# Expert tiles of 128 slots with the rows as the stationary operand, and shared-branch groups moved into the last division's wait

**Trace summary.** The page is one execution under the profiler, slowest core; times in us unless marked ns, Lnnn a source line. Parts: engine busy times, 40 slices in busy tenths (PEclk is TensorE's granted clock), DMA queues, the critical chain, the costliest instruction groups (busy, mean ns, idle before and its releaser), DMA issues.

```text
span 3399.6 us, 53246 instructions; the slowest of 8 cores (3389.9 to 3399.6 us)
## 1 busy us (share of the span) xinstructions
PE 3243.4 (95%) x17031; PEld 1342.5 (39%) x17280; DVE 1287.1 (38%) x1493; ACT 2339.1 (69%) x2399; POOL 596.9 (18%) x846
## 2 busy tenths in 40 slices
PE   7999999999999999999999999999798999999998
PEld 3442222332333333333323333332344777777443
DVE  2331333343444434343433434343564222222343
ACT  1118999999999999999999999999201222222222
POOL 3331101111110101111011100100001333333344
PEclk9999999999999999999999999999899999999999
DMA  6222132233334324234324311132334465656675
GB/s 91 38 38 38 32 62 50 60 77 71 63 69 75 60 62 91 57 63 81 63 58 77 78 43 27 44 72 60 125 112 149 153 205 183 188 152 202 206 240 186
DMA packets 113124, 322.96 MB, mean 95 GB/s; under 512 B 19744, under 2 KB 37408, under 8 KB 101600
## 3 DMA queue, kind: packets, MB, share of 16 engines
q0 software_dynamic: 61856, 193.55, 27.4%
q1 hardware_dynamic: 51008, 125.98, 10.7%
HBM read 439.29 MB, written 117.18 MB: 164 GB/s over the span
## 4 chain that ended last, share of the span: by engine, by line
PE 89%; issue 3%; ACT 3%; DVE 2%; DMA 1%; POOL 1%; another core or an unknown queue 0%; ACTq 0%; DVEq 0%; POOLq 0%
PE psS L368 20%; PE psA L381 19%; PE psA L383 12%; PE psS L627 5%; PE psS L632 5%; PE psS L569 3%; PE psMV L350 3%; PE psS L574 3%; ACT pt L709 3%; PE psMV L646 2%; PE psA L646 2%; PE psMV L393 2%; PE psS L323 2%; PE psS L338 1%; PE psS L609 1%
## 5 line engine op out<-in xcount | busy, mean ns | idle before, releaser
L709 ACT ACTIVATE pt<-psS,biasb 128x1024 bf16<-128x1024 f32 x2048 | 2074.1, 1164 | 51.9 <-PE psS L370 44.5
L368 PE MATMUL psS<-qs,kt 64*128 64x512 bf16 x2048 | 779.2, 381 | 57.7 <-ACT pt L709 1.6
L381 PE MATMUL psA<-pt,va 128*65 128x512 bf16 x2048 | 828.4, 405 | 2.8 <-DVE astg L823 2.4
L370 PE MATMUL psS<-qs,kt 64*128 64x512 bf16 x2048 | 792.6, 387 | 0.0
L383 PE MATMUL psA<-pt,va 128*65 128x512 bf16 x2048 | 776.8, 379 | 0.0
L368 PEld LDWEIGHTS psS<-qs,kt 64*128 64x128 bf16 x2048 | 189.4, 93 | 877.5 <-issue 870.5
L720 ACT ACTIVATE ss<-psS 128x512 bf16<-128x512 f32 x158 | 94.2, 597 | 588.5 <-PE psS L632 346.7
L829 DVE RECIPROCAL dn<-dn 64x512 f32<-64x512 f32 x128 | 427.6, 3341 | 5.1 <-DMA dn<-sums 5.1
L381 PEld LDWEIGHTS psA<-pt,va 128*65 128x65 bf16 x2048 | 220.9, 108 | 475.8 <-issue 475.8
L1249 POOL TENSOR_TENSOR sq<-qs 128x512 bf16<-128x512 bf16 x64 | 76.1, 1189 | 939.1 <-DVE qs L806 939.1
L383 PEld LDWEIGHTS psA<-pt,va 128*65 128x65 bf16 x2048 | 227.4, 111 | 0.0
(11 more groups left out here) (205 smaller groups left out, 2967.2 us busy)
## 6 DMA issues: line engine op xcount, KB each, us to landing
moegu<-moew POOLq DMA_DIRECT2D x32, 1024.0 KB, 9.8
ysd<-yst SPq DMA_DIRECT2D x94, 256.0 KB
dn<-sums SPq DMA_DIRECT2D x64, 256.0 KB, 3.5
moedn<-moew POOLq DMA_DIRECT2D x16, 1024.0 KB, 9.7
wq<-wqi POOLq DMA_DIRECT2D x63, 256.0 KB, 4.1
xt<-xti POOLq DMA_DIRECT2D x15, 1024.0 KB, 14.4
rr<-xrow SPq DMA_DIRECT2D x28, 512.0 KB, 4.0
out<-rcf SPq DMA_DIRECT2D x24, 512.0 KB, 4.3
```

Of the source, the lines that this page charges most:

```text
L368: pe.matmul(psS[m % 2][:, 0:QT], kt[0:64, k:k + 128], qs[0:64, q:q + QT], start=True, stop=True)
L370: pe.matmul(psS[m % 2][:, QT:E2], kt[64:128, k:k + 128], qs[64:128, q:q + QT], start=True, stop=True).then_inc(*sig("S", m))
L381: pe.matmul(psA[0:65, 0:QT], va[:, v:v + 65], pt[:, o:o + QT], start=(j == 0), stop=(j == NJ - 1))
L709: ac.activation(pt[:, o:o + E2], psS[m % 2][:, :], AF.Exp, bias=biasb[:, n % 4:n % 4 + 1], scale=0.125).then_inc(*sig("E", m))
```

**Starting point.**

| what | value |
| --- | --- |
| median of 3 runs | 3401.36 us (3399.98 to 3575.63) |
| profiled execution, its own time | 3401.17 us |
| its span on the slowest core (4) | 3399.6 us (the cores: 3389.9 to 3399.6) |
| PE busy | 3243.4 us, 95% |
| ACT, DVE, POOL busy | 69%, 38%, 18% |
| chain that ended last, by engine | PE 89%, issue 3%, ACT 3%, DVE 2%, DMA 1%, POOL 1% |
| granted TensorE clock, mean of the core | 0.989 |
| window 2380 to 2480 us | PE busy 72.81 of 100 us, granted clock 0.84 |
| window 2660 to 2760 us | PE busy 99.53 of 100 us, DMA share 0.58, 191 GB/s |

**Computes.**

```python
x = layernorm(x + attention(x))            # 16 heads of 64, two sequences of 2048 per core, bo added
x = layernorm(x + ffn(x))

def ffn(x):                                # T = 4096 tokens, D = 1024, 16 experts, top 2, F = 512, FS = 1024
    shared = silu(x @ Sg) * (x @ Su) @ Sd
    probs = softmax(x @ Wr)
    topk_p, topk_i = top_k(probs, 2)
    cw = zeros(T, 16).add(topk_p at topk_i)
    routed = sum over e of  (silu(x @ Wg[e]) * (x @ Wu[e]) @ Wd[e]) * cw[:, e]
    return routed + shared
```

**Modification.**

- The tile size TS goes from 256 to 128 slots, so the number of tiles NRT goes from 47 to 79, in three runs of 27, 27 and 25.
- Gate and up are each made by 8 matmuls of 512 columns, with the transposed rows stationary and the weights moving. The product has slots on the partitions, so it is transposed by 4 matmuls before down, and VectorE copies it out of PSUM. Down is 8 matmuls of 512 columns. A tile is 24 matmuls of 512 columns and 12 transposes.
- ScalarE copies all transposed rows of a tile; the two halves of the result are copied by ScalarE and VectorE. Gathered rows have four buffers, results four.
- Groups 0 to 3 of the shared branch's tile 0 are issued around block 27's turn and ahead of the last four blocks' projection. The ranks come behind the down part of shared tile 0. The matmuls that turn slots into tokens come behind groups (2, 6) and (3, 5) and no longer behind (2, 1) and (3, 1).
- The diagonal matrices, made in one piece ahead of the first tile before, are made two to a tile in the first 32 tiles.
- The first load of expert weights waits for the last of those slot matmuls; tiles 4 and 5 of the transposed rows are loaded one tile later.

```diff
-TS = 256
+TS = 128
+RUN = (NRT + 2) // 3
+TILES = [RUN * s + r for r in range(RUN) for s in range(3) if RUN * s + r < NRT]
+PREV = [max([j for j in range(i) if TILES[j] // RUN == TILES[i] // RUN], default=None) for i in range(NRT)]
...
+            def rt_turn(i):
+                pe.wait_ge(*at("xsr%d" % (i % 4), i))
+                if i == 0:
+                    claim("psMV")
+                else:
+                    pe.wait_ge(*at("xa", i - 1))
+                pb = M.bitcast(BF16)
+                for c in range(NCH):
+                    x = (i % 4) * 1024 + c * 128
+                    tr = pe.transpose(pb[:, c * TS:(c + 1) * TS], xsr[:, x:x + 128], cid[:, :])
+                tr.then_inc(*sig("tt", i))
+
+            def rt_gate(i):
+                b = gu_bank(("r", i, 0))
+                pe.wait_ge(*at("wt%d" % (TILES[i] // RUN), i))
+                pe.wait_ge(*at("xa", i))
+                claim(b.name)
+                for kc in range(NCH):
+                    x = ((i % 2) * NCH + kc) * TS
+                    mm = pe.matmul(b[:, 0:QT], xrt[:, x:x + TS], wg(i, kc), start=(kc == 0), stop=(kc == NCH - 1))
+                mm.then_inc(*sig("gt", i))
+
+            def rt_up(i):
+                b = gu_bank(("r", i, 0))
+                for kc in range(NCH):
+                    x = ((i % 2) * NCH + kc) * TS
+                    mm = pe.matmul(b[:, QT:E2], xrt[:, x:x + TS], wu(i, kc), start=(kc == 0), stop=(kc == NCH - 1))
+                mm.then_inc(*sig("gu", ("r", i, 0)))
+                freed[b.name] = ("hm", ("r", i, 0))
+
+            def rt_hturn(i):
+                pe.wait_ge(*at("hm", ("r", i, 0)))
+                if i > 0:
+                    pe.wait_ge(*at("hv", i - 1))
+                pb = V.bitcast(BF16)
+                for fc in range(4):
+                    h = (i % 2) * 512 + fc * 128
+                    tr = pe.transpose(pb[:, fc * TS:(fc + 1) * TS], hr[:, h:h + 128], cid[:, :])
+                tr.then_inc(*sig("th", i))
...
+                for hf in range(2):
+                    for fc in range(4):
+                        h = (i % 2) * 512 + fc * TS
+                        mm = pe.matmul(psA[:, hf * QT:(hf + 1) * QT], ht[:, h:h + TS], wd(i, fc, hf),
+                                       start=(fc == 0), stop=(fc == 3))
...
+            sh_gu(0, fcs=(0, 1))
+            pe.wait_ge(*at("x1n", 27))
+            claim("V")
+            for c in range(NCH):
+                turn(27, c, x1, V)
+            freed["V"] = ("xtv", 27)
+            sh_gu(0, fcs=(2,))
+            claim("V")
+            for c in range(NCH):
+                route_mm(27, c, x1t, V)
+            freed["V"] = ("lgv", 27)
+            sh_gu(0, fcs=(3,))
...
             for t in range(4):
-                sh_gu(t)
+                sh_gu(t, fcs=range(4 if t == 0 else 0, 8))
+                sh_dn(t)
                 if t == 0:
                     ranks()
-                sh_dn(t)
             rt_turn(0)
             for i in range(NRT):
-                rt_gu(i)
+                rt_gate(i)
+                if i > 0:
+                    rt_hturn(i - 1)
+                rt_up(i)
                 if i + 1 < NRT:
                     rt_turn(i + 1)
                 if i > 0:
                     rt_dn(i - 1)
+            rt_hturn(NRT - 1)
             rt_dn(NRT - 1)
...
-            diagonals()
-            x_out(0)
+            ve.wait_ge(*at("slot", 1))
+            ve.wait_ge(*at("tix", 0))
             for i in range(NRT):
+                if i > 0:
+                    h_out(i - 1)
                 h_mult(("r", i, 0))
-                h_mult(("r", i, 1))
-                if i + 1 < NRT:
-                    x_out(i + 1)
                 if i > 0:
                     y_out(i - 1)
+                if i < NB:
+                    diagonals(i)
...
-                if i >= 3:
-                    gp.wait_ge(*at("gu", ("r", i - 3, 1)))
+                if PREV[i] is not None:
+                    gp.wait_ge(*at("gu", ("r", PREV[i], 0)))
                 k = TILES[i]
-                b = k // 16
+                b = k // RUN
                 gp.indirect_dma_start(wring[:, b * 12288:b * 12288 + 8192], None, moegu,
                                       bass.IndirectOffsetOnAxis(ap=widx[:, k:k + 1], axis=0),
                                       bounds_check=last_row, oob_is_err=False).then_inc(*sig("wt%d" % b, i, 16))
```

More of the change, by code:

```diff
@@ L35 @@
 NSTG = 24
-TILES = [16 * s + r for r in range(16) for s in range(3) if 16 * s + r < NRT]
+RUN = (NRT + 2) // 3
+TILES = [RUN * s + r for r in range(RUN) for s in range(3) if RUN * s + r < NRT]
+PREV = [max([j for j in range(i) if TILES[j] // RUN == TILES[i] // RUN], default=None) for i in range(NRT)]
+LAST = [max(i for i in range(NRT) if TILES[i] // RUN == s) for s in range(3)]
 VB = 16 * 65
@@ L134, in write_program @@
         sbt("gap_t", [128, 24576], BF16, st_)
+        s7 = ExitStack()
+        ow = sbt("ow", [128, 2 * NB * 2 * NRT], BF16, s7)
+        s7.close()
         rrt = sbt("rrt", [128, 4 * 1024], F32, st_)
@@ L187, in write_program @@
         sbt("gap_f", [128, 512], BF16, sc)
-        hr = sbt("hr", [128, 2 * 4 * TS], BF16, sc)
-        ss = sbt("ss", [128, 2 * QT], BF16, sc)
+        hr = sbt("hr", [128, 2 * 512], BF16, sc)
+        ht = sbt("ht", [128, 2 * 512], BF16, sc)
         sc.close()
-        itab = x1tl[:, 0:608].bitcast(F32)
+        itab = x1tl[:, 0:416].bitcast(F32)
         onr = stg[:, 8 * 1024:16 * 1024]
-        onw = xrt[:, 0:2 * NB * 2 * NRT].rearrange("p (c a i) -> p c a i", c=2 * NB, a=2)
-        cmpk = tmp[0][:, 0:256]
+        onw2 = ow[:, :]
+        onw = onw2.rearrange("p (c a i) -> p c a i", c=2 * NB, a=2)
+        cmpk = tmp[0][:, :]
         cmpt = wring[:, 0:2 * NRT * NE].bitcast(F32)
@@ L241, in write_program, with wg, wu @@
         AFTER_FC = {4: (4, 5, 6, 7), 5: (1, 3, 5, 7), 6: (1, 3, 5, 7), 7: (1, 3, 5, 7)}
[L243 to L249, removed]
+        def wg(i, kc):
+            b = (TILES[i] // RUN) * 12288 + kc * 512
+            return wring[:, b:b + 512]
+        def wu(i, kc):
+            b = (TILES[i] // RUN) * 12288 + 4096 + kc * 512
+            return wring[:, b:b + 512]
         def wd(i, fc, hf):
-            b = (TILES[i] // 16) * 12288 + 8192 + fc * 1024 + hf * 512
+            b = (TILES[i] // RUN) * 12288 + 8192 + fc * 1024 + hf * 512
             return wring[:, b:b + 512]
@@ L264, in write_program @@
                 GU["s", t, fc] = len(GU)
-        GU["t", 0, 0] = len(GU)
         for i in range(NRT):
-            for fp in range(2):
-                GU["r", i, fp] = len(GU)
-            if i + 1 < NRT:
[L270 to L273, removed]
+            GU["r", i, 0] = len(GU)
         for t in range(4, 8):
@@ L283, in write_program @@
                 DN["s", t, b] = len(DN)
-        for i in range(NRT):
-            for tb in range(2):
-                DN["r", i, tb] = len(DN)
         for c in range(32):
             DN["c", c] = len(DN)
-        SK = [k for k in GU if k[0] != "t"]
+        SK = list(GU)
         SS = {k: n for n, k in enumerate(SK)}
@@ L485, in tensor_program @@
                 background(*divmod(m, NJ))
[L488 to L513, removed]
             def add_up(c):
@@ L551, in invert, with sh_gu @@
                 claim(b.name)
[L552 to L557, removed]
+                for blk in range(NB):
+                    mm = pe.matmul(b[:, 0:2 * NRT], onr[:, blk * TS:(blk + 1) * TS],
+                                   onw2[:, (k * NB + blk) * 2 * NRT:(k * NB + blk + 1) * 2 * NRT],
+                                   start=(blk == 0), stop=(blk == NB - 1))
                 mm.then_inc(*sig("iv", k))
                 freed[b.name] = ("ivv", k)
-            def sh_gu(t, c0=None):
+            def sh_gu(t, c0=None, fcs=range(8)):
                 pe.wait_ge(*at("xst%d" % (t % 2), t))
-                for fc in range(8):
+                for fc in fcs:
                     b = gu_bank(("s", t, fc))
@@ L578, in sh_gu @@
                     freed[b.name] = ("hm", ("s", t, fc))
-                    if t in (2, 3) and fc == 1:
+                    if (t, fc) in ((2, 6), (3, 5)):
                         invert(t - 2)
@@ L601, in rt_turn @@
             def rt_turn(i):
-                b = gu_bank(("t", i, 0))
-                pe.wait_ge(*at("xsr%d" % (i % 3), (i, 1)))
-                claim(b.name)
[L605 to L635, removed]
@@ L637, in rt_dn @@
-            def rt_dn(i):
[L638 to L649, removed]
+                pe.wait_ge(*at("xsr%d" % (i % 4), i))
@@ new lines, in rt_dn @@
+            def rt_dn(i):
+                pe.wait_ge(*at("hv", i))
+                pe.wait_ge(*at("wd%d" % (TILES[i] // RUN), i))
+                claim("psA")
+                for hf in range(2):
[3 more added lines that the diff above has]
+                                       start=(fc == 0), stop=(fc == 3))
+                mm.then_inc(*sig("dn", ("r", i)))
```

(179 more changed lines are left out.)

155 lines of the change are left out of this document (54 added, 101 removed).

**After the run.** New time over old: 0.9882, so faster.

| | before | after |
| --- | --- | --- |
| median | 3401.89 us (8 runs) | 3364.51 us (8 runs) |
| ratio of the times | 1 | 0.9882, interval 0.9849 to 0.9914 |
| spans of the profiled execution's cores | 3389.9 to 3399.6 us | 3319.0 to 3344.9 us |
| busy PE on the slowest core | 3243.4 us | 3202.6 us |

A forecast was written before the change was run, and what follows sets the result against it. TensorE was taken to bound the expert stage. Gains of 72 us in the tiles and others outside made about 99 us, less 15 us of stalls and 5 us at the start: net about 79 us, 3322 us, range 3300 to 3350 us.

The forecast's parts named there:

- TensorE's own work in the tiles: Expert stage: 79 tiles of 5.84 us take 461 us where 47 took 533, 72 us less.
- first gate of the tiles earlier: Ahead of the expert tiles: removed waits and moved shared groups, less a new wait, start the first gate 22.6 us earlier.
- waits for weights in the tiles: Expert tiles: runs changing expert in adjacent tiles make TensorE wait for weight transfers, 15 us lost.
- what comes behind the tiles: From the last expert tile to the kernel's end: no cost was forecast, 0 us.
- the forecast without its stalls: Whole kernel: the forecast gain leaving out the 15 us of waits for expert weights, 94 us.
- Moving the diagonals: Ahead of the first expert tile: the wait for VectorE's diagonals goes, 11.8 us gained.
- moving the ranks: Outside the expert tiles: TensorE's wait for the ranks goes, 3.8 us gained.
- moving the shared groups: Around the last division's wait: 13.8 us of TensorE work fills idle time, delaying the division about 2 us; 12 gained.
- a new wait: Ahead of the first expert tile: 6.3 MB start only some 21 us before their use, 5 us lost.
- The case against: Expert tiles: some 15 later expert changes each stall TensorE 7 us, the clock falling after each; 105 us lost, 3407 us.

**Why the prediction was wrong: right stage, but too much expected outside the tiles and too little lost to transfers.**

**What happened.** About 40 us were gained (ratio 0.9882; 3401.89 to 3364.51 us by the medians), 79 were forecast, and the time lies above the range of 3300 to 3350 us. The gain comes from the expert stage: 79 short tiles without waits take 468.0 us where 47 long ones took 535.8. In the kernel's mean core, of the profiled executions, four terms add up to the gain of 59.8 us:

| term | forecast, us | measured, us |
| --- | --- | --- |
| TensorE's own work in the tiles | 72 | 67.8 |
| first gate of the tiles earlier | 22.6 | 11.3 |
| waits for weights in the tiles | -15 | -13.6 |
| what comes behind the tiles | 0 | -5.8 |

The rest of the loss lies between this mean core and the slowest core of the usual run: the profiled execution, the shortest of seven, gained 54.7 us.

Two steps failed. The larger is the gain outside the tiles. With every change of weights skipped, so that none of these transfers could cost anything, the changed kernel took 3333.7 us, ratio 0.9795, a gain of 70 us, where the forecast without its stalls is 94: 24 of the 39 us that are missing have nothing to do with the transfers. The other step is the cost of the transfers of experts' weights, which come too late when two or three runs of tiles change expert close together: 15 us were put down for it, and by the two ratios they cost 30. The same skip in the kernel before changed nothing (0.9983, interval 0.9933 to 1.0032).

**TensorE's own work in the tiles: right.** 5.84 us a tile were forecast from the steps of matmuls before, 5.85 were measured, 72 us of gain were forecast against 67.8; the rest is the first gate at a low clock (3.2 to 3.6 us instead of 1.89), two waits of 1.4 us for the first tiles' copies and the last tile's drain.

**The start of the tiles: failed.** Moving the diagonals was forecast to give 11.8 us, moving the ranks 3.8 and moving the shared groups 12, less 5 for a new wait: together the first gate should start 22.6 us earlier. It came 11.3 us earlier (2633.8 to 2622.5, mean of the cores). Three of these sizes were wrong:

- The groups: with them put back alone the first gate started 5.9 us later, so the move gives half of the 12. I took the wait of the last four blocks' output projection to be for the division alone, with VectorE's extra work delaying it by 2 us. In the changed kernel TensorE waits 9.5 us there, for the product of the fourth moved group, as the bank that the projection needs is freed by that product and VectorE makes it behind the division. The seven projection matmuls (3.15 us) that ran ahead of the division come behind it, and the next shared group starts at 2442.99 us where it started at 2435.74 with the groups put back. Of the 13.8 us of work that was moved, 7.25 go there.
- The ranks: their wait of 3.8 us went, but in the same stretch (2440 to 2612 us) TensorE now waits 3.1 us for products of VectorE, as the down part follows its groups directly, and 1.5 us for a result. Its waits there are 5.0 to 6.5 us on the eight cores, where they were 4.4. The move was worth nothing.
- The rows of the first tile, behind 6.3 MB of weights, cost a wait of 5.1 to 9.8 us, 7.5 in the mean, instead of 5. Issuing them first did not help (2621.6 us): VectorE and with it TensorE then wait for the shared branch's last stores, while the DMA share is 1.00.

**Behind the tiles: put at nothing.** This part became 5.8 us longer (224.9 to 230.7 us). The load of the transposed tile 4 of the rows now stands behind the store of the last result but one: on core 3 it is issued at 3108.43 us, 2.1 us before TensorE is through with the tiles, where it had 11.8 us before. TensorE waits 3.9 to 5.9 us for it. The list of changes names this reordering and the forecast gave it no cost.

**Waits for weights: mechanism right, size for the mean core.** The 15 us are close to the 13.6 us that the mean core's tiles lost in the profiled execution. But the time is that of the slowest core, whose tiles there took up to 488.1 us while the luckiest core had 468.1. With changes in one of the three runs of tiles only, the kernel took 3336.1 us, as without any. How much the slowest core pays is not settled: 30 us by the two ratios, but 11 to 13 us when the skip (3329.70 to 3337.40 us) is compared with the changed kernel with its groups put back (3346.59 to 3353.12 us), measured together with it, less the 5.9 us of that one's later start. In one such stretch 36 us at a DMA share of 0.9 and more and 311 to 333 GB/s carried nearly three experts' weights, and a tile's lead is about 13 us: on core 3 the load began at 2697.11 us and its gate was due at about 2710. The Trainium skill, page "DMA: Bandwidth & Descriptors", section "Where 436 GB/s comes from", puts what memory gives one core at about 358 GB/s, so that 3.1 MB alone would take 8.8 us by the page's figure, an estimate. On core 3 the rate stays a little under it, but core 7 moved 397 to 420 GB/s in each of three windows of 4 us from 2700 us on, so here the figure is no bound for short stretches.

**The case against: an error in the sum.** The forecast's worst case, 15 stalls of 7 us, was added up to 3407 us and left out its own 5 us for the start; with them it is 3412. Nothing near it came: in the profiled execution the longest wait for weights was 6.7 us, and no core had more than six of them.

**The slowest core.** Without transfers of weights the slowest of the profiled cores stood 13.2 us over the mean (3335.9 against 3322.7); in the kernel before it was 5.0. Without these transfers the first gate starts between 2616.0 and 2628.7 us on the different cores, and what is behind the tiles takes 228 to 236 us. Why the same core, with the same tokens, waits more in one run than in another is open: no trace of a run near 3387 us exists, and contention between cores was not tried. That the long runs are long on the cores of one die only, one of the chip's two halves of four cores (cores 2 and 3 took 3356 to 3371 us in each of them, the cores of the other die at most 3346 us) would fit it, and so would rates of 311 GB/s on one core and 420 on another under the same share.

**What to carry to other kernels.**

Halving a tile halves the time for every transfer that is tied to tiles, not just the arithmetic: divide what arrives in the worst cluster, not on average, by the rate that saturated windows show, and compare it with the lead in the new tile's length. If the loads depend on data, size their stalls for the slowest core of the usual run, and look for the scatter in the run times. Do not add up waits that go as if they were time gained: follow the chain behind each, as another wait may stand there (here 27.6 us of waits and moved work, with 5 us for a new wait, brought the next stage 11.3 us forward and not 22.6). Work moved into a wait brings its own chain: ask which buffer it holds, and who frees it in what order. And look at every reordered load, at the end of a stage too.

**What the runs showed of the hardware.**

- In this kernel a load whose indices are all out of bounds cost no time that shows, 3333.68 against 3333.46 us with 152 of them issued or not (ratios 0.9795 and 0.9798, each known to about 0.003), but the profile's bytes read from HBM count it in full: 535.99 against 296.92 MB, a difference of 239.1 MB, which is 76 times 3.146 MB. The rise of 96.7 MB from before to after fits the same count: 32 more tiles' loads, 100.7 MB, less 3.9 MB of gathered rows. The counter does not give the traffic here; the windows' GB/s do.
- A wait for DMA of a few microseconds can also lower the clock: after 4.92 us of waiting, with one group of 1.89 us in the 8.5 us before, a gate of eight matmuls took 3.57 us instead of 1.89, with a granted clock of 0.70 in that window. Not every wait does it: on the same core a wait of 1.75 us for weights left the next gate at 1.89 us. The Trainium skill, page "TensorE: Matmul & The Clock Gate", section "HAM oscillation — how this bites in real kernels", describes a matmul kernel that falls back in clock at each wait for DMA; this trace agrees for the long wait, with 0.73 and 0.70 in the two windows at the wait and 1.00 in those on either side.
